# Cross-attention and expert FFN: the value products of a batch in one visit, between the scores and the transposed scores

**Profile.** The page is one execution under the profiler, slowest core; times in us unless marked ns, Lnnn a source line. Parts: engine busy times, 40 slices in busy tenths (PEclk is TensorE's granted clock), DMA queues, the critical chain, the costliest instruction groups (busy, mean ns, idle before and its releaser), DMA issues.

```text
span 1594.5 us, 39584 instructions
## 1 busy us (share of the span) xinstructions
PE 1506.3 (94%) x15438; PEld 1210.1 (76%) x15438; DVE 1188.9 (75%) x2880; ACT 891.7 (56%) x1450; POOL 424.2 (27%) x600
## 2 busy tenths in 40 slices
PE   6899999999999999999999999879999999999998
PEld 5677777777778777878877787757777777777776
DVE  4787788767887788778777877667777777777775
ACT  4567666666667667767776777543342423333332
POOL 3223222222223223222322232112323232222221
PEclk9999999999999999999999999999999999999999
DMA  7466545554566556645654665402221212121221
GB/s 185 120 174 164 156 126 154 150 152 135 141 161 160 153 137 162 170 135 154 162 155 133 157 167 145 117 30 70 66 68 54 80 54 80 54 80 54 70 64 40
DMA packets 150480, 190.89 MB, mean 120 GB/s; under 512 B 17631, under 2 KB 101146, under 8 KB 150298
## 3 DMA queue, kind: packets, MB, share of 16 engines
q1 hardware_dynamic: 150298, 188.38, 43.1%
HBM read 53.01 MB, written 33.55 MB: 54 GB/s over the span
## 4 chain that ended last, share of the span: by engine, by line
PE 89%; DVE 5%; issue 3%; ACT 2%; DMA 1%; SPq 0%; ACTq 0%
PE s_ps L1195 12%; PE st_ps L1213 12%; PE pp_ps L1075 11%; PE pv_ps L1023 9%; PE s_ps L980 8%; PE pp_ps L1048 7%; PE st_ps L1008 7%; PE pp_ps L1083 5%; PE pp_ps L1069 4%; PE pv_ps L1031 3%; PE t_ps L999 3%; DVE negmax L729 2%; PE pp_ps L1161 2%; PE s_ps L1202 2%; ACT pT L636 1%
## 5 line engine op out<-in xcount | busy, mean ns | idle before, releaser
L729 DVE TENSOR_REDUCE negmax<-s_ps 128x8 f32<-128x1024 f32 x256 | 312.4, 1221 | 90.7 <-PE s_ps L980 83.4
L585 ACT ACTIVATE pT<-st_ps 128x1024 f32<-128x1024 f32 x256 | 262.7, 1026 | 101.9 <-PE st_ps L1008 101.8
L1213 PE MATMUL st_ps<-w_hi,q_packed 128*128 128x256 f32 x1024 | 213.2, 294 | 0.7 <-DVE q_packed L840 0.7
L1195 PE MATMUL s_ps<-k_packed,w_hi 128*128 128x512 f32 x512 | 172.8, 419 | 18.4 <-ACT pT L636 18.4
L1023 PE MATMUL pv_ps<-pT,v 128*32 128x128 f32 x4096 | 166.5, 278 | 24.8 <-DVE attn L742 12.5
L456 POOL TENSOR_TENSOR q_parts<-q,q_parts 128x1024 bf16<-128x1024 f32 x32 | 68.3, 2134 | 446.0 <-ACT q_parts L579 446.0
L980 PE MATMUL s_ps<-k_packed,q_packed 96*128 96x128 bf16 x2048 | 158.7, 221 | 18.4 <-issue 13.7
L1213 PEld LDWEIGHTS st_ps<-w_hi,q_packed 128*128 128x128 f32 x1024 | 168.4, 189 | 9.8 <-issue 6.4
L628 ACT ACTIVATE offhotT<-pv_ps 96x512 bf16<-96x512 bf16 x31 | 18.4, 592 | 253.1 <-PE pv_ps L1182 253.1
L1008 PE MATMUL st_ps<-q_packed,k_packed 98*128 98x128 bf16 x2048 | 158.9, 221 | 0.2 <-DMA q_packed<-negmaxT 0.2
L980 PEld LDWEIGHTS s_ps<-k_packed,q_packed 96*128 96x128 bf16 x2048 | 124.1, 98 | 44.3 <-issue 29.0
(11 more groups left out here) (179 smaller groups left out, 3511.7 us busy)
## 6 DMA issues: line engine op xcount, KB each, us to landing
q_packed<-q_parts SPq DMA_DIRECT2D x192, 256.0 KB, 3.8
k_packed<-k_parts SPq DMA_DIRECT2D x192, 256.0 KB, 4.4
xin<-in_x_dram SPq DMA_DIRECT2D x32, 512.0 KB, 3.8
cin<-in_ctx_dram SPq DMA_DIRECT2D x32, 512.0 KB, 3.9
x_scratch<-xb SPq DMA_DIRECT2D x32, 512.0 KB, 4.3
xin<-x_scratch SPq DMA_DIRECT2D x32, 512.0 KB, 4.6
out_dram<-xb SPq DMA_DIRECT2D x32, 512.0 KB, 3.2
q_packed<-negmaxT SPq DMA_DIRECT2D x128, 8.0 KB
```

The lines of the kernel that those rows point to most:

```text
L585: a.activation(pT[u % 2][:], st_ps[:], ACT.Exp, scale=DH ** -0.5).then_inc(s_exp, 1)
L729: v.tensor_reduce(own, s_ps[:].rearrange("p (h s) -> p h s", s=P), AX_X, ALU.max, negate=True).then_inc(s_red, 1)
L1195: t.matmul(h_ps[m % 2], w[:, c, e, :].bitcast(F32R), x[n % 2][:, c, :].bitcast(F32R), start=(k == 0 and c == 0), stop=False)
L1213: t.matmul(o, h[n % 2][:, m, tok].bitcast(F32R), w[:, m, :].bitcast(F32R), start=(m == 0 and k == 0), stop=False)
```

**Old kernel.**

| what | value |
|---|---|
| median of 3 runs | 1589.47 us (1589.0 to 1594.07) |
| profiled execution, time / span | 1596.52 us / 1594.5 us |
| TensorE busy (products) | 1506.3 us, 94% |
| VectorE busy | 1188.9 us, 75% |
| ScalarE busy | 891.7 us, 56% |
| granted TensorE clock | 0.993 of full speed |
| value products (L1023, 128*32) | 4096 records, 166.5 us busy, 278 ns each |
| chain that ended last | TensorE 89%, VectorE 5%, issue 3%, ScalarE 2% |

**Reference program.**

```python
# x, ctx: [128 batches, 128 tokens, 256]; 16 heads of 16; 8 experts of width 64
q = layernorm(x) @ wq.T + wq_b;  k = ctx @ wk.T + wk_b;  v = ctx @ wv.T + wv_b
probs = softmax(q_h @ k_h.T / sqrt(16))          # per head, 128 x 128
x = x + concat_h(probs @ v_h) @ wo.T + wo_b
top1 = argmax(x @ Wg.T)                          # one expert per token
xhat = layernorm(x)
for e in range(8):
    h = gelu((xhat * ln_scale[e] + ln_bias[e]) @ W1[e] + b1[e])
    x += (top1 == e) * (h @ W2[e] + b2[e])       # all from the x before the loop
```

**Patch.** The 8 value products of each of two units become one visit of 16, once per batch, in the even step between `scores` and `scoresT`; it waits for the exponentials of both units. `turn_pv` goes to the end of that even step, and `norm` on VectorE always stands ahead of `maxima` in the odd step (before only at u=5). ScalarE copies `pv_ps` in the even step ahead of `exp`. The transpose of the maxima takes a 128-column operand whose columns from 32 on are zero, and the mask product of the FFN takes 96 rows (rows from 8 on of `far_sel` are zero) where it took 8. Waits on the count of value visits follow the new count.

```diff
-        far_sel = sb("far_sel", [E, MC * EC, HID], BF16)
+        far_sel = sb("far_sel", [3 * EP, MC * EC, HID], BF16)
 
 
         wqT, wkT, wvT, woT = ([sb(n + part, [P, C, D]) for part in ("_hi", "_lo")] for n in ("wqT", "wkT", "wvT", "woT"))
@@ -117,13 +117,14 @@
         v1 = [sb(f"v{n}", [P, GB, H, HP]) for n in range(2)]
         xb = [sb(f"xb{n}", [P, GB, D]) for n in range(2)]
         negmax = [sb(f"negmax{n}", [P, HC]) for n in range(4)]
-        negmax_p = [sb(f"negmax_p{n}", [P, 2, HC, C], BF16) for n in range(2)]
+        negmax_wide = [sb(f"negmax_wide{n}", [P, P], BF16) for n in range(2)]
         negmaxT = [sb(f"negmaxT{n}", [2 * H, P], BF16) for n in range(2)]
         pT = [sb(f"pT{n}", [P, HC * P]) for n in range(2)]
 
 
         w_in = [pT[k // 2][:, k % 2 * 512:(k % 2 + 1) * 512].rearrange("p (c d) -> p c d", c=C) for k in range(4)]
         w1_raw = pT[1][:].rearrange("p (c e h) -> p c e h", c=C, e=E)
+        negmax_p = [wide[:, 0:2 * H].rearrange("p (i j m) -> p i j m", i=2, m=C) for wide in negmax_wide]
         recip = sb("recip", [P, H])
         uvT = sb("uvT", [P, 512])
         attn = sb("attn", [P, H, DH])
@@ -158,6 +159,7 @@
         pp_ps = [psum(f"pp_ps{n}", [P, 512]) for n in range(2)]
         pv = pv_ps[:].rearrange("p (h d) -> p h d", h=H)
         attnT_ps = t_ps[:, 0:D]
+        maxT_wide = t_ps[:, D:D + P // 2].bitcast(BF16)
         maxT_ps = t_ps[0:2 * H, D:D + P // 2].bitcast(BF16)
 
         def slot(m, j):
@@ -182,7 +184,7 @@
             "bias_rows_transposed", "bias_columns_kept", "expert_rows_transposed", "expert_columns_kept"))
         s_c1T, s_c1, s_boT, s_ffw = (sem(n) for n in (
             "ffn_bias_in_psum", "ffn_bias_kept", "bo_in_psum", "ffn_weights_step"))
-        s_rowh = sem("bias_rows_by_head")
+        s_rowh, s_wide = sem("bias_rows_by_head"), sem("max_columns_cleared")
 
         ld_x, ld_c = [sem(f"x_loaded{n}") for n in range(2)], sem("ctx_loaded")
         st_x2 = [sem(f"x2_stored{n}") for n in range(2)]
@@ -438,6 +440,8 @@
             g.tensor_copy(ident_bf[:], ident[:]).then_inc(s_const, 1)
             g.memset(ones_row[:], 1.0).then_inc(s_const, 1)
             g.memset(far_sel[:], 0.0).then_inc(s_pc, 1)
+            for wide in negmax_wide:
+                g.memset(wide[:, 2 * H:P], 0.0).then_inc(s_wide, 1)
 
             def norm(n):
 
@@ -538,7 +542,7 @@
                 a.copy(negmaxT[b % 2][:], maxT_ps).then_inc(s_mte, 1)
 
             def keep_pvT(n, b):
-                act.wait_ge(s_pv, at(UNITS, n, C * (b + 1)))
+                act.wait_ge(s_pv, at(GB, n, b + 1))
                 wait(act, s_tpv, at(GB, n, b))
                 a.copy(uvT[:], pv_ps[:]).then_inc(s_uv, 1)
 
@@ -581,7 +585,7 @@
             def exp(n, u):
                 act.wait_ge(s_st, at(UNITS, n, u + 1))
 
-                wait(act, s_pv, at(UNITS, n, u - 1))
+                wait(act, s_pv, at(GB, n, u // C))
                 a.activation(pT[u % 2][:], st_ps[:], ACT.Exp, scale=DH ** -0.5).then_inc(s_exp, 1)
 
             def keep_weight(k):
@@ -630,7 +634,7 @@
             def gelu(n, m):
                 act.wait_ge(f_h, at(MC, n, m + 1))
                 if n == 0:
-                    act.wait_ge(s_pv, at(UNITS, LAST, UNITS - 1 + m // 2))
+                    act.wait_ge(s_pv, GB * GROUPS)
 
                 wait(act, f_hl, at(MC, n - 1, m + 1))
                 a.activation(hidden32[m], h_ps[m % 2], ACT.Gelu, bias=c1[:, m:m + 1]).then_inc(f_he, 1)
@@ -648,8 +652,8 @@
                     done = turned_at(n, u)
                     if done and u % 2 == 0:
                         keep_attn(*done)
-                    if done and u % 2 == 1:
-                        keep_pvT(*done)
+                    if u % 2 == 0 and turned_at(n, u + 1):
+                        keep_pvT(*turned_at(n, u + 1))
                     if more2 and u == 6:
                         item(n + 2, 3)
                     exp(n, u)
@@ -901,12 +905,10 @@
                     if more2 and u == 6:
                         rest_of_attn(*done)
                         lower(n + 2, 3)
-                    if more2 and u == 5:
+                    if done and u % 2 == 1:
                         norm(*done)
                     if later(n, u, 3):
                         maxima(*later(n, u, 3))
-                    if done and u % 2 == 1 and not (more2 and u == 5):
-                        norm(*done)
                     for rows_due in due:
                         stats_of(*rows_due)
                     if done and u % 2 == 0 and not (more2 and u == 6):
@@ -988,7 +990,7 @@
                 done = turned_at(n, C * b - 2) if b > 0 else turned_at(n - 1, UNITS - 2)
                 if done:
                     pe.wait_ge(s_ate, at(GB, *done) + 1)
-                t.transpose(maxT_ps, negmax_p[b % 2][:].rearrange("p i j m -> p (i j m)"), ident_bf[:]).then_inc(s_mt, 1)
+                t.transpose(maxT_wide, negmax_wide[b % 2][:], ident_bf[:]).then_inc(s_mt, 1)
 
             def turn_attn(n, b, kept):
                 pe.wait_ge(s_nrm, at(GB, n, b + 1))
@@ -1009,19 +1011,18 @@
                                   packed[0][n % 2][0:KP + 2, slot(m, j), tok], start=True, stop=True)
                 mm.then_inc(s_st, 1)
 
-            def values(n, u):
-                b, m = u // C, u % C
-                pe.wait_ge(s_exp, at(UNITS, n, u + 1))
-                if m == 0:
-                    wait(pe, s_nrm, at(GB, n, b))
-                if u == 0:
+            def values(n, b):
+
+                wait(pe, s_nrm, at(GB, n, b))
+                if b == 0:
                     pe.wait_ge(s_pe, at(ITEMS, n, ITEMS))
-
-                for j in range(HC):
-                    h = m * HC + j
+                for h in range(H):
+                    m, j = h // HC, h % HC
+                    if j == 0:
+                        pe.wait_ge(s_exp, at(UNITS, n, C * b + m + 1))
                     strip, block = h % 4 * HP, h // 4 * P
                     mm = t.matmul(pv_ps[strip:strip + HP, block:block + P], v1[n % 2][:, b, h, :],
-                                  pT[u % 2][:, j * P:(j + 1) * P], start=True, stop=True)
+                                  pT[m][:, j * P:(j + 1) * P], start=True, stop=True)
                 mm.then_inc(s_pv, 1)
 
             def turn_pv(n, b):
@@ -1146,6 +1147,7 @@
             pe.wait_ge(s_c1, 1)
             for u in range(3):
                 scores(0, u)
+            pe.wait_ge(s_wide, 2)
             turn_max(0, 0)
 
             def turn(n, c):
@@ -1199,7 +1201,7 @@
 
                 if m == 0:
                     pe.wait_ge(f_ote, at(1, n, 1))
-                t.matmul(h_ps[m % 2], far_sel[:, EC * m:EC * (m + 1), :], offhotT[n % 2][0:E, :],
+                t.matmul(h_ps[m % 2], far_sel[:, EC * m:EC * (m + 1), :], offhotT[n % 2][:],
                          start=False, stop=True).then_inc(f_h, 1)
 
             def output(n, b):
@@ -1215,21 +1217,19 @@
                 t.matmul(o, onehotT[n % 2][:, tok], b2p[:], start=False, stop=True).then_inc(f_y, 1)
 
             def even(n, u):
-                ahead, nxt, done, before = later(n, u, 3), later(n, u, 2), turned_at(n, u), later(n, u, -1)
+                ahead, nxt, done, kept = later(n, u, 3), later(n, u, 2), turned_at(n, u), turned_at(n, u + 1)
                 if ahead:
                     scores(*ahead)
+                if kept:
+                    values(*kept)
                 scoresT(n, u)
                 items(n, u)
-                if u == 4:
-                    values(*before)
                 if done:
                     project_out(*done)
-                if u == 6:
-                    values(*before)
                 if nxt:
                     turn_max(nxt[0], nxt[1] // 2)
-                if u in (0, 2) and before[0] >= 0:
-                    values(*before)
+                if kept:
+                    turn_pv(*kept)
                 if n == LAST and u == 6:
                     gate(0)
 
@@ -1238,10 +1238,7 @@
                 if ahead:
                     scores(*ahead)
                 scoresT(n, u)
-                if done:
-                    turn_pv(*done)
                 items(n, u)
-                values(n, u - 1)
                 if n == LAST and u == 5:
                     pe.wait_ge(s_const, CONSTS)
                     pe.wait_ge(s_ffw, FFW)
@@ -1250,7 +1247,7 @@
                 if done:
                     turn_attn(*done, nxt)
                 if n == LAST and u == 7:
-                    values(n, u)
+                    values(n, u // C)
                     turn_logits(0)
 
             def group(n):
```

**Effect.** Change in run time: -3.1%.

The changed kernel takes 1542.97 us against 1591.68 us for the kernel before, timed beside it: a ratio of 0.9692 with a 95% interval from 0.9665 to 0.9719, so 3.1% faster. One of its four timed executions took 1610.5 us at a granted clock of 0.845 and is not in the ratio.

The account below looks back on a forecast made before the run. The prediction took TensorE to bound both stages. From 1589 us it subtracted 57 us for fewer narrow visits and 12 us for the FFN mask product, and added 22 us given back: 1542 us, range 1518 to 1572 us.

Parts of the forecast that it names:

- what is given back: Attention, odd steps grown uneven: a late remainder or exponential costs 0.6 to 0.8 us per group, about 22 us in all.
- TensorE's own stream bounds both stages: Both stages: TensorE, busy 94% of the span, sets the time, so shortening its stream counts until another engine's wait takes over.
- five narrow visits fewer a group: Attention: five fewer at 0.35 to 0.47 us, less four wide transposes, save 1.5 to 2.1 us per group, 48 to 67 us.
- A narrow visit costs 0.47 us to enter and leave: Attention, visit of 16 value records on TensorE: about 0.27 us entering plus 0.20 us leaving, beyond 0.37 us for the records.
- The FFN term: FFN mask product: 0.10 us entry and 0.09 us leaving, three visits a group, up to 18 us, taken as 12 us.
- the chain that was forecast: Attention, odd step: VectorE waits for turn_pv, runs norm 0.6 us, then maxima 1.22 us, and the next scores wait for those.
- the chance of 0.88 for faster: Whole kernel: chance 0.88 of being faster by over 0.3%.
- the strongest way to a loss: Attention: that chain, with the exponential held behind the values, stalls each step pair over 0.6 us, ending at 1600 us.

**Why the time came out as predicted, and which steps did not.**

The forecast was 1542 us, and 1542.97 us was measured. That the two lie so close is luck: one step was priced too high, one gain was not in the sum, and what is given back was put too low.

The measured gain, in the traces, is 13.7 us in the FFN and 38.8 us in attention over 31 groups, and these are its causes. In the FFN it is the mask product on 96 rows instead of 8. In attention the largest part, 23.3 us, came when the value products, still in two visits a batch, `turn_pv` and norm had their new places and order (978.3 to 955.0 us). Merging the two visits gave 12.8 us more (to 942.2 us), and widening the transposes of the maxima ahead of both 2.7 us. The clock has a part in these sizes. The granted TensorE clock was half in stretches of 3.41 us: five of them in the kernel before, three with the wide operands, one with the new places and two visits, three after the change. At 1.7 us each, an estimate, the new places and order give 19.9 us at equal clock, the merging 16.2 us and the widening nothing, and 3.4 of the 38.8 us are clock.

- **TensorE's own stream bounds both stages, so five narrow visits fewer a group shorten the kernel: right in kind, too large in size.** They were forecast at 48 to 67 us, ahead of what is given back. At the 0.24 us that a visit costs they are 1.2 us a group, 37 us in all, and merging and widening shortened attention by 15.5 us net. A narrow transpose of the maxima cost 10.4 us once the visits were merged, since it then stood alone, though widening it first gave only 2.7 us, since three of four shared a visit with the values.
- **A narrow visit costs 0.47 us to enter and leave: wrong, it costs 0.24 us.** With the value products in two visits again, and with the transpose of the maxima from 32 columns again, the timeline gives 0.24 us a visit. The forecast had read 0.27 us for the entry and 0.20 us for the exit. The 0.27 us of entry held 0.17 us of another thing: the value products of an odd step waited for norm of the batch before, which stood behind the maxima on VectorE and ended at 508.93 us, 0.10 us ahead of the visit at 509.03 us. The trace marks no wait there, as the products before it were still counted busy. With norm ahead of the maxima and nothing else changed, the visit came 0.33 us behind the projection instead of 0.50 us. Of the exit, 0.07 us was the records' own time: 16 records took 0.44 us (1.01 us for 32 less 0.57 us for 16) and not 0.37 us. In the last two groups, where no projections hide the wait for norm, it is bare. Timeline of the kernel before: VectorE's row ahead of the visit at 509.03 us, then a visit in the last groups with VectorE's row ahead of it:

```profile
508.51 0.42 DVE L742 TENSOR_TENSOR attn<-pv_ps,recip 128x256 f32<-128x256 f32 x1
1026.22 0.42 DVE L742 TENSOR_TENSOR attn<-pv_ps,recip 128x256 f32<-128x256 f32 x1
1026.80 0.64 PE L1023 MATMUL pv_ps<-pT,v 128*32 128x128 f32 x16 [1.51 <-DVE attn L742]
1027.37 0.44 PE L999 MATMUL t_ps<-ident,attn 128*128 128x128 f32 x2
```

  The last two stores of x2 follow 28.7 and 27.0 us after the ones before them in the kernel before, and 24.1 and 23.2 us after the change: 8.4 of the 38.8 us. From 100 to 950 us all four visits of odd steps start 0.10 to 0.15 us behind norm's end in nearly every group of the kernel before. The change removes this wait, because a visit now comes half a pair of steps after norm: between 100 and 950 us norm ended 1.7 us or more ahead of each. So the gross gain had two reasons and not one. A group of the steady middle went from 31.43 to 30.29 us, 1.14 us net, while its waits over 0.15 us grew from 0.33 to 1.62 us: 2.4 us gross, more than the 1.5 to 2.1 us forecast. Five visits fewer at 0.24 us are 1.2 us of it, and the other half is left to waits on VectorE that are gone. That the wait for norm is most of the 23.3 us of the new places and order is argued from these rows; how they divide was not isolated. Norm first alone, in the kernel before, made it 26 us slower, since it delayed the maxima and with them `aT_lo`.
- **Why a change of width costs anything.** The Trainium skill ("TensorEngine Tiling (Array Packing)", Key Properties) says that changing the tiling mode drains TensorE. The traces agree so far as each change has a price: 0.09 to 0.10 us ahead of a 32-column visit, behind projections, transposes and scores alike, and 0.24 us for entry and exit together.
- **The FFN term, 12 us from the mask product: right as a sum, with two pieces that are off.** With 8 rows again the FFN took 503.1 us, with 96 rows 488.9 us: 14.2 us. A mask product ahead of a hidden product cost 0.28 us and not 0.19 us, but less of it reached the time: a steady group was 0.60 us ahead behind its four mask products and 0.45 us at its end.
- **Given back, 0.6 to 0.8 us a group or 22 us, by norm ahead of the maxima: too small, and mostly at another place.** The group above gave back 1.3 us. In the attention stage TensorE waited for the maxima at the scores only 2.1 us in 850 us. It waited 35.6 us (12.7 us before) at the scores of the next group, for the last copy of packed key rows, which is issued behind a store; and 14.0 us, 0.5 us a group, at the transpose of the maxima, in the seventh of a group's eight steps. This error and the one on the gross gain nearly cancelled. With the store moved behind the copy the kernel took 1528.07 us, attention 14.0 us less, and the wait fell to 7.4 us; about 5 of the 14 us are the three stretches at half clock, which did not occur there. Then the waits for the maxima (10.3 us) and for the output addition (7.0 us) came up. So the chain that was forecast exists, one place behind the copy.
- **The range 1518 to 1572 us and the chance of 0.88 for faster** held; the strongest way to a loss, a stall of over 0.6 us in each pair of steps, did not come: the two pairs of steps with full projections showed no stall over 0.15 us, and gained 0.53 and 0.39 us.

**What to carry to other kernels.**

Price a change of operand width from a spot where no semaphore can be holding the instruction: here 0.17 of the seeming 0.47 us was an unseen wait for another engine. And undo the parts of a change one by one: here the new places and order were worth more than the visits saved. Merge visits first and widen stragglers after: a narrow product that shared a visit with others was nearly free here. And when the bounding engine's stream gets shorter, look at what has a length of its own per group, a chain over three engines and a DMA queue here, and at what is issued ahead of its last link: moving one store gave another 14 us. Count the stretches at a lower clock before two traces are subtracted.

**What the runs showed of the hardware beyond that.**

A short transpose on 128 columns behind 128-column products took 0.06 us, its 32-column form 0.24 us more, though it holds a quarter of the columns. The mask product with 96 rows takes no longer than with 8 (0.39 us both), and the hidden product behind it starts 0.04 us after it instead of 0.32 us; part of that comes back as a longer first product (0.65 us to the next group of rows against 0.56 us). Adding 0.24 us to TensorE's stream four times a group showed only 10 to 13 us over 31 groups, 0.08 to 0.10 us each; with eight of them, in a kernel where the DMA wait was mostly gone, the share was no larger (20.8 us).

In the nine traces of attention that have a stretch at half clock, each such stretch starts within 2.4 us of the end of a wait of TensorE of 0.8 us or more. The kernel with the store moved has none of them and still about ten waits of that length, so not each long wait brought one.
